# Pair scores of seven members by matmul with scaled weights, in place of elementwise products

## What was changed

The ring loses seven members. Their pairs (47 + 46 + ... + 41 = 308 columns) are no longer made as products: VectorE multiplies the 32 weight columns of each chunk by each of the seven members, for each group, into `scaled_w`, and TensorE multiplies the ringed members by these weights, straight into the score columns. ScalarE makes the pairs of two members still, the 8th and 9th (40 and 39 columns). The ring has 39 members and 19 rows without a half row; VectorE makes 12 or 13 of them, GpSimd the others. `pairs` has 820 columns per group, so segment 2 has 68 columns besides the 308. TensorE waits for ScalarE's pairs ahead of segment 1.

```diff
-    XH = 0
+    XH = 7
     HEADS = 2
     LEAD = XH + HEADS
     RN = G - LEAD
@@
-    ROWS_DVE = (16, 17, 16, 17)
-    ROWS_DVE_LAST = (15, 15, 15, 15)
+    ROWS_DVE = (12, 13, 12, 12)
+    ROWS_DVE_LAST = (11, 11, 11, 11)
@@
+        scaled_w = sb("scaled_w", [P, 2, CH, QB, XH, CT])
@@ GpSimd, multiply
                     nc.gpsimd.tensor_tensor(rows_of(q % 2, k0, ROWS + 1 - k0),
                                             repeated(ringed[:, q, :, LEAD:G], ROWS + 1 - k0),
-                                            ring_from(q, k0, ROWS + 1 - k0), ALU.mult)
-                    half = pairs[:, q % 2, :, :, HALF_AT:HEADS_AT].rearrange("p c b i -> p (c b) i")
-                    nc.gpsimd.tensor_tensor(half, ringed[:, q, :, LEAD:LEAD + HALF],
-                                            ringed[:, q, :, LEAD + HALF:G], ALU.mult).then_inc(s_epool, 1)
+                                            ring_from(q, k0, ROWS + 1 - k0), ALU.mult).then_inc(s_epool, 1)
@@ VectorE, step
                         here = members[:, q % 2, 0:U * G].rearrange("p (u i) -> p u i", i=G)
+                        for c in range(CH):
+                            head = here[:, c * QB:(c + 1) * QB, 0:XH]
+                            nc.vector.tensor_tensor(
+                                scaled_w[:, q % 2, c, :, :, :],
+                                bass.AP(head.tensor, head.offset, list(head.ap) + [[0, CT]]),
+                                bass.AP(weights[:, c, :].tensor, weights[:, c, :].offset,
+                                        [weights[:, c, :].ap[0], [0, QB], [0, XH], [1, CT]]), ALU.mult)
                         for k0, nk, done in ((1, ROWS_FIRST, s_first_seg),
                                              (1 + ROWS_FIRST, rows_dve(n, q) - ROWS_FIRST, s_edve)):
...
+                dve.wait_ge(s_scaled, 1)
                 steps(dve, step)
@@ TensorE, step
                         pe.wait_ge(s_epool, quads_to(n, q))
+                        pe.wait_ge(s_eact, quads_to(n, q))
                         make_scores(q, 1)
-                        pe.wait_ge(s_eact, quads_to(n, q))
                         make_scores(q, 2).then_inc(s_score, 1)
```

## The computation

```python
v = person_embed[group]                     # 512 x 48 x 256
iu, ju = np.triu_indices(48, k=1)           # 1128 pairs
e = v[:, iu, :] * v[:, ju, :]
h = sigmoid(einsum('bpd,dh->bph', e, W1) + b1)          # HID = 30
a = sigmoid(einsum('bph,ho->bpo', h, W2) + b2)[..., 0]
a_hat = softmax(a, axis=1)
second = einsum('bpd,bp,d->b', e, a_hat, p)
y = sigmoid(first + second) * 2 - 1
```

## Baseline

| | before |
|---|---|
| median of 3 runs | 853.24 us (852.84 to 857.44) |
| profiled execution, time | 852.95 us |
| profiled execution, span | 851.2 us |
| VectorE (DVE) busy | 837.8 us, 98% |
| GpSimd (POOL) busy | 794.2 us, 93% |
| TensorE matmul (PE) busy | 736.3 us, 86% |
| ScalarE (ACT) busy | 715.7 us, 84% |
| VectorE products (L405) | 823.9 us in 256 instructions |
| chain of waits | DVE 58%, issue 29%, POOL 10%, PE 2% |
| mean granted clock of TensorE | 0.965 |

### One profiled run, no edit

One profiled execution on the slowest core, in us unless ns is written; L12 is line 12 of the kernel. 1 busy time (PEld: TensorE's weight loads), 2 busy tenths in 40 slices (PEclk: granted clock), 3 DMA queues, 4 the chain that ended last, 5 costly groups with the idle time before them and its releaser, 6 DMA issues.

```text
span 851.2 us, 25734 instructions
## 1 busy us (share of the span) xinstructions
PE 736.3 (86%) x9672; PEld 320.2 (38%) x9672; DVE 837.8 (98%) x302; ACT 715.7 (84%) x2573; POOL 794.2 (93%) x464
## 2 busy tenths in 40 slices
PE   4989898899898898898998888988989989988985
PEld 1334334344343343333443343433433333334432
DVE  6999999999999999999999999999999999999997
ACT  4889879888888888898897888888898887879994
POOL 7899999999999999999999999999999999999995
PEclk9999999999999999999999999999999999999998
DMA  3112212112112211211212112121122114412111
GB/s 44 37 36 40 37 32 41 36 30 41 39 30 39 41 30 37 41 32 37 39 34 37 36 37 37 32 41 36 30 43 37 31 38 121 114 37 42 32 27 51
DMA packets 21010, 34.76 MB, mean 41 GB/s; under 512 B 13116, under 2 KB 13360, under 8 KB 20992
## 3 DMA queue, kind: packets, MB, share of 16 engines
q0 software_dynamic: 9216, 25.37, 16.9%
q1 hardware_dynamic: 11776, 9.19, 3.6%
HBM read 29.99 MB, written 4.48 MB: 40 GB/s over the span
## 4 chain that ended last, share of the span: by engine, by line
DVE 58%; issue 29%; POOL 10%; PE 2%; DVEq 1%; DMA 1%; ACT 0%; POOLq 0%; ACTq 0%
DVE pairs L405 57%; POOL pairs L304 7%; POOL gathered L286 2%; POOL pairs L308 1%; PE score L492 1%; DVEq L177 0%; DMA gathered<-in_table_dram,soon_idx 0%; PE members L458 0%; DVEq L399 0%; DMA raw_soon<-in_r_group_dram 0%; POOL group_of L338 0%; ACT hidden L610 0%; POOL oct_of L340 0%; PE score L479 0%; ACT all_gates L598 0%
## 5 line engine op out<-in xcount | busy, mean ns | idle before, releaser
L405 DVE TENSOR_TENSOR pairs<-members,ringed 128x3312 f32<-128x3312 f32 (+3 forms) x256 | 823.9, 3298 | 0.3 <-ACT ringed L570 0.3
L492 PE MATMUL score<-pairs,weights 128*32 128x376 f32 x6144 | 539.8, 501 | 4.5 <-DVE pairs L405 3.3
L304 POOL TENSOR_TENSOR pairs<-ringed 128x2208 f32<-128x2208 f32 (+2 forms) x128 | 531.1, 4149 | 4.4 <-PE score L492 1.7
L580 ACT ACTIVATE pairs<-ringed 128x47 f32<-128x47 f32 (+1 forms) x2048 | 472.3, 326 | 0.0
L492 PEld LDWEIGHTS score<-pairs,weights 128*32 128x32 f32 x6144 | 185.8, 113 | 279.7 <-issue 229.7
L610 ACT ACTIVATE hidden<-score,bias 128x1128 f32<-128x1128 f32 x127 | 152.6, 1202 | 113.1 <-PE score L492 113.1
L286 POOL DMA_INDIRECT gathered<-in_table_dram,person_idx x186 | 180.5, 971 | 38.5 <-issue 35.4
L458 PE MATMUL members<-ident,gathered 128*128 128x128 f32 (+1 forms) x512 | 129.4, 305 | 83.6 <-DVE pairs L405 77.4
L458 PEld LDWEIGHTS members<-ident,gathered 128*128 128x128 f32 (+1 forms) x512 | 71.1, 139 | 179.3 <-issue 128.7
L479 PE MATMUL score<-hidden,gate_w 128*32 128x94 f32 x2976 | 73.0, 246 | 13.2 <-ACT hidden L610 9.2
L479 PEld LDWEIGHTS score<-hidden,gate_w 128*32 128x32 f32 x2976 | 59.9, 110 | 55.4 <-ACT hidden L610 54.6
(11 more groups left out here) (68 smaller groups left out, 29.6 us busy)
## 6 DMA issues: line engine op xcount, KB each, us to landing
gate_rows<-gates SPq DMA_DIRECT2D x372, 5.9 KB
gathered<-in_table_dram,person_idx POOLq DMA_INDIRECT x186, 3.5
sum_rows<-hidden SPq DMA_DIRECT2D x124, 17.6 KB
all_gates<-gate_rows SPq DMA_DIRECT2D x1, 1692.0 KB, 7.5
all_sums<-sum_rows SPq DMA_DIRECT2D x1, 1692.0 KB, 13.4
all_gates<-gate_rows SPq DMA_DIRECT2D x1, 493.5 KB, 4.6
all_sums<-sum_rows SPq DMA_DIRECT2D x1, 493.5 KB, 5.5
last_sums<-hidden SPq DMA_DIRECT2D x12, 5.9 KB
```

Source lines behind the costliest of these rows:

```text
L304: nc.gpsimd.tensor_tensor(rows_of(q % 2, k0, ROWS + 1 - k0), repeated(ringed[:, q, :, LEAD:G], ROWS + 1 - k0), ring_from(q, k0, ROWS + 1 - ...
L405: nc.vector.tensor_tensor(rows_of(q % 2, k0, nk), repeated(here[:, :, LEAD:G], nk), ring_from(q, k0, nk), ALU.mult).then_inc(done, 1)
L492: last = nc.tensor.matmul(score[CT * t:CT * (t + 1), q % 2, s, 0:width], weights[:, c, :], pairs[:, q % 2, c, t, s * SEG:s * SEG + width], ...
L580: last = nc.scalar.activation(pairs[:, q % 2, c, t, col:col + G - 1 - a], ringed[:, q, u, a + 1:G], ACT.Copy, scale=ringed[:, q, u, a:a + 1])
```

## Forecast, written ahead of the run

VectorE was taken to set the pace, with TensorE level after the change; 6.15 us per quad over 128 quads plus about 29 us of ends gave 816 us, range 802 to 860.

## Timing with the edit

Run time went down by 3.6%.

| | before | after |
|---|---|---|
| median | 854.28 us (852.84 to 857.44, 4 runs) | 824.09 us (819.80 to 827.43, 4 runs) |
| ratio | | 0.9639, 95% interval 0.9577 to 0.9701 |
| profiled execution: time, span | 852.95, 851.2 us | 821.4, 819.7 us |
| VectorE busy | 837.8 us | 795.6 us |
| GpSimd busy | 794.2 us | 754.8 us |

A forecast was written before the change was run, and what follows sets the result against it.

The forecast's parts named there:

- VectorE's new sum: VectorE's four product instructions per quad, 5614 elements: 5.85 + 0.22 = 6.07 us, 0.37 us less than before.
- TensorE level with VectorE: TensorE's work per quad, with the matmuls it takes over, comes to 5.9 to 6.3 us, level with VectorE.
- the scores from `pairs`: TensorE's remaining score matmuls per quad: eight 376-column groups, 2.5 to 2.7 us, plus four 68-column groups, 0.3 us.
- the small matmuls: TensorE's 28 new groups of about 44 columns per quad: some 45 to 60 ns a group, 1.3 to 1.7 us.
- The rival: TensorE's small groups held by issue or weight loading, about 80 ns each: 6.75 us per quad, near 893 us; slower 0.19.
- The pace of 6.15 us a quad with 29 us of ends: Whole kernel: 6.15 us taken per quad, and start and end as before, about 29 us, giving 816 us.
- its sum falls: GpSimd gets slightly larger ring rows but loses the half row of 598 ns, so its total falls; no total given.

## Afterwards

### Why the prediction was right, and what it left out

**The main cause.** The kernel before was paced by VectorE, and the change makes VectorE's products cheaper: 5614 elements in a quad of four groups in place of 6072. Without waits they come to 780.3 us where 823.9 were. That this count is what made the kernel faster is shown: with one row of products (312 elements) a quad moved back from GpSimd to VectorE, and all else of the change in place, VectorE had 5926 elements in four instructions, its products took 823.2 us and the time was 1.0011 (0.9970 to 1.0053) of the kernel before, while the change has 0.9639. GpSimd was busy 680.6 us in that run, less than in the changed kernel, so its relief is not the gain.

**VectorE's new sum, forecast 6.07 us a quad:** 6.11 in the trace (three quads of 6.03 and one of 6.35). Right; the 1.04 ns an element and about 0.06 us an instruction of the kernel before carried over to the scaled weights. One of them, 896 elements, takes 1079 ns, of which the neighbours overlap some 0.09 us.

**TensorE level with VectorE, forecast 5.9 to 6.3 us (the parts add up to 5.7 to 6.3):** the level was right, in part by luck. With half of the scaled weights left out, 1.0 us a quad less for VectorE, the steady pace stayed at 6.14 us, TensorE was busy 98% of the middle of the run and 91% of the chain of waits was its own. There its parts were 2.98 us a quad for the scores from `pairs` (forecast 2.8 to 3.0), 1.89 for the small matmuls (1.3 to 1.7), 0.99 for the transposes and 0.60 for the gates: 6.46, of which it was busy 6.02, since neighbouring parts overlap. So the small matmuls cost more than forecast, and the overlap, which the sum left out, made up for it. A group of four small matmuls, forecast at 45 to 60 ns, took 39 ns in the run with the row moved back, where TensorE paused in every quad (28 groups in 1.30 us, some 0.2 of it the fill, an estimate: twelve groups take 4.00 us with 376 columns and 1.18 with 94), and about 63 ns where it hardly paused (1.97 us). That a group costs no more than 39 ns by columns is shown by the run that put the same 308 columns into 16 groups: 1.28 to 1.30 us.

**The rival, 893 us with groups at the 80 ns of the 94-column bursts:** it didn't come. Groups of about 44 columns took 39 ns, half as long for half of the columns, so those bursts were held by their columns and not by issue.

**The pace of 6.15 us a quad with 29 us of ends, 816 us:** the pace is 6.14 in the steady part. That it came so close is luck too, for 6.15 was taken from within 5.9 to 6.3 and not worked out. What was short is the rest: 821.4 in the profiled execution less 128 quads of 6.14 us leaves 35.5 us, not 29. The end became 2.5 us longer, and 4 us more than at the steady pace go by ahead of it. The term mis-sized is TensorE's instruction stream, which the sum left out. In the first pass through its longer code TensorE stopped three times for 1.4 to 2.1 us, and VectorE's waits of 1.47, 1.78 and 1.31 us behind these stops are 4.6 of the 7.0 us that it waited for scores; a wait of 1.57 us in the last step has no such stop ahead of it, and its cause is open. A fourth stop, 1.6 us in the last step, lies on the chain of work that ended last. The runs with fewer matmul instructions, with half the columns or with all of them, cut VectorE's wait to 0.1 and 0.5 us and took 0.9477 (0.9402 to 0.9552) and 0.9502 (0.9423 to 0.9582) of the kernel before. With the row moved back TensorE's instructions are the same, its stops in the first pass were 0.8 to 1.3 us, and VectorE waited 1.1 us for scores: the stops cost little where TensorE has slack. That these stops are the loading of code is argued from their place in straight runs of matmuls and from the packets on the instruction queue, one of which starts 0.2 to 1.1 us ahead of each of the four stops; others of the 11 packets in the first pass came without a stop, and no run took the loading alone away. The Trainium skill, "Runtime: NRT & Kernel Launch", section "Instruction fetch mechanics", says that an engine's instructions come through a DMA queue in blocks of 16 KiB; the 0.28 MB in 17 packets agree.

**GpSimd: "its sum falls".** It did, from 794.2 to 754.8 us, but the forecast didn't see that it lands on the same level.

```profile
L305 POOL TENSOR_TENSOR pairs<-ringed 128x2184 f32<-128x2184 f32 (+2 forms) x128 | 561.2, 4385 | 9.4 <-PE score L498 6.8
...
L287 POOL DMA_INDIRECT gathered<-in_table_dram,person_idx x186 | 180.9, 973 | 38.2 <-issue 35.8
```

Products of 561 us, gathers of 181 and 38 us of issue ahead of those make 6.09 us a quad. With VectorE and TensorE both relieved, by 1.0 us and by half of the new matmuls, the span was still 810.9 us, that of the run with TensorE alone relieved (810.6), and GpSimd led the chain with 52%. So three engines stand at 6.09 to 6.14 us a quad. Relieving VectorE or TensorE alone was worth 11 to 14 us by the ratios (0.9639 fell to 0.9509 and 0.9477); between the fastest runs it is 4.6 and 8.2 us (819.8 us against 815.2 and 811.6), and 9.4 us for both together (810.4), hardly more than for TensorE alone. GpSimd alone was not relieved.

**The clock.** TensorE's granted clock rose from 0.965 to 0.996, and its longest sums of waiting, before and after, are these (us in total, times, longest):

```profile
PE members L458 <- DVE pairs L405: 77.4, 60, 1.7
...
PE score L498 <- DVE pairs L410: 48.4, 65, 5.0
```

That the shorter wait is why the clock rose is not shown: with half of the new matmuls left out TensorE waited 120.2 us for VectorE's products at a granted clock of 0.994. The clock is a companion of the gain and not its reason: with the row moved back it was 0.997 and the gain was gone.

### What to carry to other kernels

Where one engine has no idle time and a cost per element, the gain of taking elements away can be worked out, here to half a per cent of the engine's own time; but only as far as the next engine, so add up each engine's busy time with its gaps of issue, per unit of work, before pricing the move. Work moved to TensorE as many small matmuls cost here by columns while TensorE had pauses (39 ns a group of four), and more when it had none (63 ns). Count its instructions in a loop body as well as their time. And where runs of one kernel differ by 8 us, as here, compare fastest with fastest before reading a gain of 5 us from medians of four.

### What the runs showed that was not expected

**A loop that no longer stays loaded.** With the new matmuls issued twice, TensorE has 38,344 matmuls and as many weight loads in 32 steps, about 2,400 instructions a step; the changed kernel has about 1,500. The first fetched 346 instruction packets and took 1436 us, some 380 us more than the highest forecast; the second fetched none from 100 to 780 us. The Trainium skill, "Runtime: NRT & Kernel Launch", section "Instruction fetch mechanics", gives TensorE room for 2048 instructions. Both traces agree with a limit between 1,500 and 2,400; no run here looked for it more closely.

**A set-up instruction that costs 8 us in some executions.** The start of the changed kernel, VectorE and GpSimd (start us, us):

```profile
10.62 0.84 DVE L392 TENSOR_SCALAR gate_w<-w_col 32x4 f32<-32x4 f32 x4
...
11.45 8.29 POOL L305 TENSOR_TENSOR pairs<-ringed 128x2184 f32<-128x2184 f32 x2 [0.16 <-ACT ringed L576]
```

and that of the run with half of the scaled weights left out:

```profile
11.20 8.21 POOL L305 TENSOR_TENSOR pairs<-ringed 128x2184 f32<-128x2184 f32 x2
11.21 8.58 DVE L392 TENSOR_SCALAR gate_w<-w_col 32x4 f32<-32x4 f32 x4
```

In the first trace GpSimd's two products start as VectorE ends the last of its four tiny tensor_scalar instructions (0.84 us for the four). In the second they start as it comes to the first, two of the four end only with GpSimd's products, and all starts 8 us late. The run with the columns in fewer matmuls had the same at its start (one instruction of L386, 8.38 us), and the run with the new matmuls twice lost 4 us to it. VectorE's large products, with one input in PSUM, take as long beside GpSimd's as without them: 3.39 to 3.40 us for 3120 elements either way. This fits the Trainium skill, "SBUF — State Buffer", section "Who interferes with whom": a tensor_scalar of VectorE in a two-port mode and a GpSimd instruction exclude each other for the whole instruction, and a VectorE instruction with at most one SBUF input outside those modes doesn't contend. The two that were held took 4.43 and 3.78 us, about as long as GpSimd's two products (4.41 and 3.84); that they run in a two-port mode no trace shows. Which happens is a matter of a few tenths of a microsecond here. The spread of about 8 us within each kernel's runs (819.8 to 827.4 us for the changed one) is of that size; that it has this reason is shown for the traced executions alone.
